# Expert tiles of 256 and of 128 rows in place of 39 equal tiles of 256

### What is the reference?

```python
probs = jax.nn.softmax(h_flat @ router_w, axis=-1)          # 4096 tokens, 8 experts
gates, idx = jax.lax.top_k(probs, TOPK)                     # TOPK = 2
gates = gates / gates.sum(-1, keepdims=True)
combine = jnp.zeros((N, E), h_flat.dtype).at[jnp.arange(N)[:, None], idx].add(gates)
hid = jax.nn.relu(jnp.einsum('nd,edf->nef', h_flat, exp_w1) + exp_b1)   # D = 256, FF = 1024
eout = jnp.einsum('nef,efd->ned', hid, exp_w2) + exp_b2
y = jnp.einsum('ned,ne->nd', eout, combine)
return x + y.reshape(x.shape)
```

### What was edited?

There are now 32 tiles of 256 rows (`WHOLE`) and 7 of 128 rows (`HALF`). An expert's whole multiples of 256 rows take whole tiles; a remainder takes one of the whole tiles that are still free, remainders over 128 rows first, and where none is free one half tile or two. The table is computed twice by one helper, for the whole and for the half tiles. The whole tiles run first, then the half tiles in a loop of their own; TensorE, ScalarE, VectorE and GpSimd treat 128 rows of them, with one output add per half tile.

```diff
-TILES = (2 * TOKENS + EXPERTS * (SLOTS - 1)) // SLOTS
+WHOLE = 2 * TOKENS // SLOTS
+HALF = EXPERTS - 1
+TILES = WHOLE + HALF
...
+                link(V.tensor_tensor(over_e, bcast(count, 2, OVER), bcast(tile_until[:], 1, OVER), ALU.is_ge))
+                link(V.tensor_reduce(q, over_e, AX, ALU.add))
+                link(V.scalar_tensor_tensor(rest, q, -float(SLOTS), count, ALU.mult, ALU.add))
+                big, small = parts[:, EXPERTS:2 * EXPERTS], parts[:, 2 * EXPERTS:3 * EXPERTS]
+                link(V.tensor_scalar(big, rest, float(P), None, ALU.is_gt))
+                link(V.scalar_tensor_tensor(small, rest, 0.0, big, ALU.is_gt, ALU.subtract))
...
+                def tile_table(number, at, tiles, rows, begin):
...
+                link(tile_table(whole, 0, WHOLE, SLOTS, queue_start[:]))
+                link(V.scalar_tensor_tensor(half_rows, whole, float(SLOTS), queue_start[:], ALU.mult, ALU.add))
+                link(V.tensor_tensor(parts[:, big_small], parts[:, big_small], taken[:, big_small], ALU.subtract))
+                link(V.scalar_tensor_tensor(half, big, 2.0, small, ALU.mult, ALU.add))
+                tile_table(half, WHOLE, HALF, P, half_rows)
...
+        class Tile(At):
+
+            def __init__(self, h, c=0, sub=SUB):
+                At.__init__(self, h, c)
+                self.sub = sub
+                self.rows = sub * P
+
+                self.subs = self.g * SUB if sub == SUB else self.g + WHOLE * (SUB - 1)
+
+        def half_tile(h, c=0):
+            return Tile(h, c, 1)
+
+        def ps_in(i, c):
+            return banks[:, c // 2, (c % 2) * SLOTS:(c % 2) * SLOTS + i.rows]
...
-                    for s in range(SUB):
+                    for s in range(i.sub):
...
-                                last = nc.tensor.matmul(ps_in(c), w[:, at], rT[:, i.par, v, k, :],
+                                last = nc.tensor.matmul(ps_in(i, c), w[:, at], features(i)[:, v, k, :],
...
+                layer_in(half_tile(WHOLE // 2, 0))
+                layer_out(Tile(WHOLE // 2, -1))
+                layer_in(half_tile(WHOLE // 2, 1))
+                layer_out(half_tile(WHOLE // 2, 0))
+                with pe.Fori(WHOLE // 2 + 1, TILES // 2) as h:
+                    for c in (0, 1):
+                        layer_in(half_tile(h, c))
+                        layer_out(half_tile(h, c - 1))
+                layer_in(half_tile(TILES // 2, 0))
+                layer_out(half_tile(TILES // 2, -1))
+                layer_out(half_tile(TILES // 2, 0))
...
-                    wait(dve, added, (i.g - 1) * SUB * 16)
+                    wait(dve, added, (i.subs - before) * 16)
```

More of the change, by code:

```diff
@@ L200, in dense @@
         tile_no = sb("tile_no", [P, TILES])
-        tile_start = sb("tile_start", [P, TOKENS // SLOTS])
-        zeros = sb("zeros", [P, EXPERTS])
+        tile_until = sb("tile_until", [P, TOKENS // SLOTS])
+        zeros = sb("zeros", [P, 3 * EXPERTS])
         counts = sb("counts", [1, EXPERTS], I32)
@@ L264, in line, with per_expert, three_per_expert @@
             return tabs[:, 3 * G + k * TILES:3 * G + (k + 1) * TILES]
-        def per_expert(k):
+        def per_expert(k, n=1):
             at = 3 * G + 2 * TILES + k * EXPERTS
-            return tabs[:, at:at + EXPERTS]
+            return tabs[:, at:at + n * EXPERTS]
+        def three_per_expert(k):
+            return per_expert(k, 3)
         over = tabs[:, 3 * G + 2 * TILES + 8 * 16:3 * G + 2 * TILES + 8 * 16 + TOKENS // SLOTS * EXPERTS]
@@ L451, in _ @@
                 iota(tile_no[:], [[1, TILES]]).then_inc(rows_cleared, 1)
-                iota(tile_start[:], [[SLOTS, TOKENS // SLOTS]]).then_inc(rows_cleared, 1)
+                iota(tile_until[:], [[SLOTS, TOKENS // SLOTS]], base=SLOTS).then_inc(rows_cleared, 1)
                 nc.gpsimd.memset(zeros[:], 0.0).then_inc(rows_cleared, 1)
@@ L1005, in _ @@
                     place_rows(At(GROUPS // 2, -1), k)
-                GRID = [P, TILES, EXPERTS]
-                count, ntiles, tile_end, tile_first, offset = (per_expert(k) for k in range(5))
+                count, first, offset, half_rows = (per_expert(k) for k in range(4))
+                parts, taken, scanned = three_per_expert(4), three_per_expert(7), three_per_expert(10)
+                q, rest, whole, half = (per_expert(k) for k in (4, 13, 14, 15))
+                big_small = slice(EXPERTS, 3 * EXPERTS)
                 dve.wait_ge(counted, 1)
@@ new lines, in _ @@
+                link(V.tensor_reduce(q, over_e, AX, ALU.add))
[3 more added lines that the diff above has]
+                link(V.scalar_tensor_tensor(small, rest, 0.0, big, ALU.is_gt, ALU.subtract))
+                link(V.tensor_tensor_scan(scanned, parts, zeros[:], 0.0, ALU.add, ALU.add))
@@ new lines, in _ @@
+                link(V.tensor_tensor(scanned, scanned, parts, ALU.subtract))
+                link(V.scalar_tensor_tensor(taken[:, big_small], scanned[:, big_small], float(WHOLE), parts[:, big_small],
+                                            ALU.is_lt, ALU.mult))
+                link(V.tensor_tensor(whole, q, taken[:, EXPERTS:2 * EXPERTS], ALU.add))
+                link(V.tensor_tensor(whole, whole, taken[:, 2 * EXPERTS:3 * EXPERTS], ALU.add))
+                def tile_table(number, at, tiles, rows, begin):
+                    some = slice(at, at + tiles)
+                    no = tile_no[:, 0:tiles]
+                    row, used, expert = line(0)[:, 0:tiles], line(1)[:, 0:tiles], tile_expert_f[:, some]
+                    GRID = [P, tiles, EXPERTS]
+                    g = grid(0)[:, 0:tiles, :]
+                    end = scanned[:, 0:EXPERTS]
+                    link(V.tensor_tensor_scan(end, number, zeros[:, 0:EXPERTS], 0.0, ALU.add, ALU.add))
+                    link(V.tensor_tensor(first, end, number, ALU.subtract))
+                    link(V.tensor_tensor(g, bcast(no, 2, GRID), bcast(first, 1, GRID), ALU.is_ge))
+                    link(V.tensor_reduce(row, g, AX, ALU.add))
+                    link(V.tensor_scalar(expert, row, -1.0, None, ALU.add))
+                    V.tensor_copy(tile_expert[:, some], expert[0:1])
+                    link(V.scalar_tensor_tensor(offset, first, -float(rows), begin, ALU.mult, ALU.add))
+                    link(V.tensor_tensor(g, bcast(expert, 2, GRID), bcast(expert_no[:], 1, GRID), ALU.is_equal))
+                    link(V.tensor_tensor(g, g, bcast(offset, 1, GRID), ALU.mult))
+                    link(V.tensor_reduce(row, g, AX, ALU.add))
+                    link(V.scalar_tensor_tensor(row, no, float(rows), row, ALU.mult, ALU.add))
+                    link(V.tensor_scalar(used, no, end[:, EXPERTS - 1:EXPERTS], None, ALU.is_lt))
+                    link(V.scalar_tensor_tensor(row, row, -float(IDLE), used, ALU.add, ALU.mult))
+                    return V.tensor_scalar(tile_row[:, some], row[0:1], float(IDLE), None, ALU.add)
@@ L1050, in experts @@
         fields = sb("fields", [P, 2, SUB, ROW - ROW_TOKEN], F16)
-        rT = sb("rT", [P, 2, 2, DC, SLOTS], F16)
+        rT = sb("rT", [P, 2, 2 * DC * SLOTS], F16)
         hid = sb("hid", [P, FC, SLOTS])
@@ L1075, in experts, with features, field @@
         PAIRS = FC // 2
-        def ps_in(c):
-            return banks[:, c // 2, (c % 2) * SLOTS:(c % 2 + 1) * SLOTS]
+        class Tile(At):
[8 more added lines that the diff above has]
+            return banks[:, c // 2, (c % 2) * SLOTS:(c % 2) * SLOTS + i.rows]
+        def features(i):
+            return rT[:, i.par, 0:2 * DC * i.rows].rearrange("p (v k s) -> p v k s", v=2, k=DC)
         def ps_out(par):
             return banks[:, 6 + par, :].rearrange("p (s d) -> p s d", d=D)
-        def field(par, place, dt):
-            return fields[:, par, :, place - ROW_TOKEN:place - ROW_TOKEN + 2].bitcast(dt).rearrange("p s o -> p (s o)")
+        def field(i, place, dt):
+            at = place - ROW_TOKEN
+            return fields[:, i.par, 0:i.sub, at:at + 2].bitcast(dt).rearrange("p s o -> p (s o)")
         def expert_of(eng, i):
@@ L1096, in load @@
                     wait(sp, in_done, (i.g - 1) * PAIRS)
-                    sp.dma_start_transpose(rT[:, i.par].rearrange("p v k s -> p (v k) s"),
-                                           queues[bass.ds(row, SLOTS), 0:D].bitcast(F16)
+                    sp.dma_start_transpose(features(i).rearrange("p v k s -> p (v k) s"),
+                                           queues[bass.ds(row, i.rows), 0:D].bitcast(F16)
                                            ).then_inc(features_loaded[i.par], 16)
                     wait(sp, meta_taken, i.g - 1)
-                    sp.dma_start(fields[:, i.par].bitcast(U32),
-                                 queues[bass.ds(row, SLOTS), D:ROW // 2].rearrange("(s p) d -> p s d", p=P)
+                    sp.dma_start(fields[:, i.par, 0:i.sub].bitcast(U32),
+                                 queues[bass.ds(row, i.rows), D:ROW // 2].rearrange("(s p) d -> p s d", p=P)
```

(132 more changed lines are left out.)

### Where does the old version spend its time?

One profiled execution on the slowest core, in us unless ns is written; L12 is line 12 of the kernel. 1 busy time (PEld: TensorE's weight loads), 2 busy tenths in 40 slices (PEclk: granted clock), 3 DMA queues, 4 the chain that ended last, 5 costly groups with the idle time before them and its releaser, 6 DMA issues.

```text
span 680.4 us, 16359 instructions
## 1 busy us (share of the span) xinstructions
PE 561.0 (82%) x4520; PEld 481.8 (71%) x4521; DVE 420.9 (62%) x1417; ACT 283.9 (42%) x631; POOL 257.4 (38%) x215
## 2 busy tenths in 40 slices
PE   0978787788623219999999999999999999999990
PEld 0755554566513218888888888888888888888880
DVE  3358988878897706655656656556556565565650
ACT  0326764665555005443533434435334344353330
POOL 4001377768787600323332223223233332223332
PEclk9858877867966559999999999999999999999995
DMA  4235646454435532433334233343342333433321
GB/s 163 82 111 189 199 149 206 141 171 155 162 120 192 175 92 79 59 40 59 50 44 62 39 54 54 40 60 48 45 62 39 54 54 40 61 46 47 46 25 23
DMA packets 84155, 60.20 MB, mean 88 GB/s; under 512 B 56020, under 2 KB 77269, under 8 KB 83989
## 3 DMA queue, kind: packets, MB, share of 16 engines
q1 hardware_dynamic: 68742, 40.13, 21.2%
q0 software_dynamic: 14304, 18.75, 16.6%
q10 hardware_dynamic: 1088, 1.07, 0.5%
HBM read 23.19 MB, written 25.46 MB: 72 GB/s over the span
## 4 chain that ended last, share of the span: by engine, by line
PE 60%; DMA 2%; issue 0%; POOL 0%; DVE 0%; ACT 0%; SPq 0%; POOLq 0%; DVEq 0%
PE banks L1152 30%; PE banks L1168 29%; DMA out<-yg,token 2%; DMA rT<-queues 0%; POOL out L1120 0%; DVE yb L1265 0%; ACT yg L1207 0%; SPq L1095 0%; POOLq L82 0%; POOLq L1126 0%; DVEq L1265 0%; SPq L1097 0%; POOLq L88 0%
## 5 line engine op out<-in xcount | busy, mean ns | idle before, releaser
L1120 POOL DMA_INDIRECT out<-yg,token x78 | 126.6, 1623 | 308.4 <-ACT yg L1207 185.0
L1152 PE MATMUL banks<-rT,w_high 128*128 128x256 f16 x1248 | 208.5, 274 | 23.3 <-DMA rT<-queues 23.3
L1152 PE MATMUL banks<-rT,w_low 128*128 128x256 f16 x624 | 171.0, 274 | 0.0
L1168 PE MATMUL banks<-w_low,hid_high 128*128 x624 | 170.1, 273 | 0.0
L1168 PE MATMUL banks<-w_high,hid_high 128*128 x624 | 170.1, 273 | 0.0
L1168 PE MATMUL banks<-w_high,hid_low 128*128 x624 | 170.1, 273 | 0.0
L1192 ACT ACTIVATE hid<-banks,feat 128x256 f32<-128x256 f32 x312 | 127.3, 474 | 66.6 <-PE banks L1152 59.6
L1152 PEld LDWEIGHTS banks<-rT,w_high 128*128 x1248 | 122.7, 98 | 38.1 <-issue 23.4
L1207 ACT ACTIVATE yg<-yb,gate 128x256 f32<-128x256 f32 x78 | 35.5, 503 | 203.9 <-DVE yb L1265 203.9
L1236 DVE TENSOR_TENSOR hid_low<-hid,hid_high 128x512 f16<-128x512 f32 x156 | 108.3, 695 | 5.3
L1234 DVE CAST hid_high<-hid 128x512 f16<-128x512 f32 x156 | 72.1, 462 | 54.1 <-ACT hid L1192 31.0
(11 more groups left out here) (164 smaller groups left out, 623.6 us busy)
## 6 DMA issues: line engine op xcount, KB each, us to landing
stage<-expert_w SPq DMA_DIRECT2D x32, 512.0 KB, 3.4
xb<-x SPq DMA_DIRECT2D x8, 512.0 KB
out<-rb SPq DMA_DIRECT2D x8, 512.0 KB, 3.2
queues<-pad_row SPq DMA_DIRECT2D x5, 260.0 KB
out<-yg,token POOLq DMA_INDIRECT x78, 3.8
queues<-pad_row ACTq DMA_DIRECT2D x4, 260.0 KB
wnow<-w_low SPq DMA_DIRECT2D x8, 128.0 KB, 3.2
queues<-h_rows,slot POOLq DMA_INDIRECT x64
```

Source lines behind the costliest of these rows:

```text
L1120: nc.gpsimd.indirect_dma_start(out=out, out_offset=bass.IndirectOffsetOnAxis(ap=token[:, i.par, s:s + 1], axis=0), in_=yg[:, i.par, s, :], ...
L1152: last = nc.tensor.matmul(ps_in(c), w[:, at], rT[:, i.par, v, k, :], start=(n == 0), stop=(n == 3 * DC - 1))
L1168: last = nc.tensor.matmul(ps_out(i.par)[:, s, :], v[:, i.par, c, s * P:(s + 1) * P], w[:, at], start=(n == 0), stop=(n == 3 * FC - 1))
```

### What were the times without the change?

| what | us |
|---|---|
| median of three runs (lowest, highest) | 686.0 (684.7, 686.81) |
| the profiled execution: its time | 682.35 |
| its span in the profile | 680.4 |
| TensorE busy in the span | 561.0 (82%) |
| VectorE busy | 420.9 (62%) |
| ScalarE busy | 283.9 (42%) |
| GpSimd busy | 257.4 (38%) |
| first expert matmul starts at | 251.8 |
| chain of work that ended last: expert matmuls (two lines) | 30% + 29% of the span |
| chain of work that ended last: output adds | 2% of the span |

### Faster or slower?

Run time went down by 4.7%.

| | before | after |
|---|---|---|
| median, us (lowest, highest) | 686.4 (684.7, 687.31) | 653.94 (652.26, 656.11) |
| ratio to before, 95% interval | | 0.9531 (0.9498 to 0.9564) |
| the profiled execution: time, span | 682.35, 680.4 | 652.26, 650.4 |
| first expert matmul starts at | 251.8 | 252.8 |
| TensorE's time for the last seven tiles | 73.4 | 47.7 |

The change saves 32.5 us; 41 were forecast. Before, the last seven tiles are seven whole ones (7 × 10.48 us). That is 6.8 us per half tile where 5.4 were forecast.

A forecast was written before the change was run, and what follows sets the result against it. TensorE was taken to bound the expert stage. From 686 us, 35 for seven half tiles and 6 for the shorter end were subtracted, the longer table being hidden: 645 us, range 639 to 654.

The forecast's parts named there:

- The cause of the gain: Expert stage: TensorE bounds it, busy for all 100 us between 300 and 400 us at full clock.
- 5.4 us for a half tile, 7 × 5.06 = 35 us saved: Expert stage, TensorE: 48 first-layer matmuls at 0.058 us plus 24 second-layer ones at 0.109; seven half tiles save 35 us.
- a little for the registers between them: Half tile's first layer: allowance for register work, raising the spacing of 128-column matmuls from 0.056 to 0.058 us.
- The row that the step rested on: Profile rows: four weight loads fit in 0.18 us, starting about 0.03 us apart, so loads would not hold short matmuls back.
- The reserve that was named: Half tiles: a 4.3 us output add and VectorE's chain might stretch each to 6.5 us, making the time 653 us.
- The longer table: Before the expert stage: twice as many small VectorE operations, some 5 us more, hidden before the first feature load.
- The end after the last matmul: Output adds at the end: the last starts about 3.3 us after the last matmul, not 9.7, saving another 6 us.
- The path to a slower kernel: Half tiles: engine hand-overs and half clock make each 12 us, total near 691 us; chance of slower 0.02.

### Why was the prediction right in kind and too high in the size?

**The cause of the gain was right.** The forecast was that TensorE bounds the expert stage and that seven half tiles in place of seven whole ones give most of the gain. The kernel went from 686.4 to 653.9 us, and in the profiled executions TensorE's time for the last seven tiles fell from 73.4 to 47.7 us, 25.7 of the 30.0 us between the two spans.

**The term that was mis-sized: 5.4 us for a half tile, 7 × 5.06 = 35 us saved.** It measured 6.8 us. The step behind it took 0.058 us from one short matmul to the next: 0.056 for its 128 columns, and "a little for the registers between them", 0.006 us per group of three matmuls. The array did run at 0.056: with the weights at fixed addresses and no output adds in the way, 48 matmuls of 128 columns took 2.68 us, and seven half tiles 37.1 us. With the addresses worked out in registers, five of the seven first layers took 4.3 to 4.5 us, 0.09 per matmul. Two address instructions per three matmuls put the groups 0.236 us apart, 0.068 more than the three matmuls need. Sixteen such rounds make 3.8 us of a first layer; part of the rest passes where the value of a semaphore wait is worked out in a register too (three times 0.093 us in the fifth half tile).

This work in registers is the main cause of the shortfall, and it was shown from both sides. Left alone, with all adds and waits of that stretch taken away, it kept the seven half tiles at 47.5 us, where fixed addresses made them 37.1 (and the time 641.1 against 633.7 us, with intervals that don't overlap). One more address instruction per group made them 68.3 us. Fixed addresses also spared each half tile the load of its expert's number, so not all of the 10.4 us between these two is shown to be the addresses'; the added instruction concerned an address alone, and cost 0.125 us per group and 2.9 us per half tile. The row that the step rested on, four weight loads 0.03 us apart, had fixed addresses: it told of the array and the loads, not of the instruction stream.

The Trainium skill, "TensorE: Matmul & The Clock Gate", section "Back-to-back issue gap", gives about 81 ns per matmul for a stream of load and matmul pairs at 128 columns, against about 56 ns by its formula for an isolated matmul; by 81 ns a half tile would take an estimated 48 × 0.081 + 24 × 0.109 = 6.5 us. The measurement here differs: pairs ran at 0.056 us as long as no address had to be worked out, so the load was not what held them.

**The first two half tiles escaped**, with 3.22 and 2.98 us: the 48 long matmuls ahead of each take 5.24 us, and in that time the stream had run ahead. In the trace's records the first address of their first layers was worked out 1.1 and 1.4 us before their first matmul, against 0.1 us in the other five.

**The reserve that was named gave nearly the right time by luck.** The forecast said that an add of 4.3 us and VectorE's chain might stretch a half tile to 6.5 us, for 653 us. In the changed kernel they don't: without any of these adds TensorE's time for the half tiles is the same within 0.3 us. They are the next limit. With fixed addresses as the only change, that time fell only to 43.0 us, because VectorE waited 7.1 us for adds of the last whole tiles to land before it could overwrite the token numbers, and TensorE then waited for VectorE. So of the 10 us missing (35 forecast, 25.7 measured), fixed addresses alone gave back about 5 in TensorE's time for the half tiles; the rest needs the adds out of the way too. The kernel's time fell by only 2 us with them, which is not clear of the noise: the stage started 1.75 us later in that profile, and the end after the last matmul was 2.0 us longer.

**The other steps held.** The longer table (43 small operations where there were 18, 6.4 us later at its end) cost nothing: from the last slot numbers to the first feature load it was 19.6 us, 19.7 before. The end after the last matmul got 6.2 us shorter, 6 were forecast. Together with the 25.7 us that makes 31.9; the spans differ by 1.9 us less, since the expert stage started 1.0 us later out of the unchanged dense stage and its first layers took 0.9 us longer (the granted clock rose to full 6.0 us after the first expert matmul, 4.3 before). The path to a slower kernel (half tiles of 12 us at half clock) did not come about: the granted clock was 1.00 from 600 to 640 us.

### What carries over to other kernels?

When work per instruction is halved, price the instruction stream as well as the array: count the register instructions that each matmul's address needs, and compare their round with the time of the matmuls that they serve; here 0.236 us hid behind 0.327 and stood out behind 0.168. A busy share near full does not show this, since the busy time of pipelined matmuls is modelled; the distance between their starts does. Before removing such a limit, look for the next one: here it took back half of the 10 us.

### What did the runs show of the hardware that was not expected?

With one more weight address per three matmuls worked out in a register, TensorE's instruction stream took 0.125 us more per group, longer than two short matmuls (0.112 us). And with fixed addresses in the half tiles as the only change, a wait of 2.1 us in a stage that had run at full clock was followed by a fall of the clock to its lower level, 1.2 GHz (granted share 0.50) for 3.4 us: the first eight matmuls after the wait started 0.11 us apart, the next ones 0.21 us apart, and 24 matmuls took 4.48 us instead of 2.62. The wait cost about as much again in clock.
